# Making the low parts of a split fp32 product with TensorE and ScalarE instead of GpSimd, beside a VectorE recurrence

## What was changed

GpSimd no longer splits anything. A high part is now a ScalarE copy in pieces of 512 columns; TensorE then forms the low part in PSUM as `I @ whole - I @ high`, where the first matmul is a plain fp32 one, with the identity scaled by the weights' gains (`dg`) or by ETA (`eI`) where the weights are scaled; ScalarE copies it out. There are 16 such pieces. The low part of the small correction table `KT` goes from GpSimd to VectorE, between the two recurrences. The second halves of the two gathers are issued by GpSimd instead of ScalarE, with semaphores of their own. The orders of PSUM banks, and of the first corrections, change with it.

```diff
             def _(pool):
...
-                def split_rows(i):
-                    n = slice(SPLIT[i] * 512, SPLIT[i] * 512 + 512)
-                    pool.tensor_copy(hi[:, :, n], g.XT[:, :, n]).then_inc(split_high, 1)
-                    pool.wait_ge(split_high, i + 1)
-                    pool.tensor_tensor(lo[:, :, n], g.XT[:, :, n], hi[:, :, n].bitcast(F32), ALU.subtract).then_inc(split_ready, 1)
-                split_rows(0)
-                pool.wait_ge(kt_made, 4)
-                for k in range(KD):
-                    pool.wait_ge(wh_ready, k + 1)
-                    pool.tensor_scalar(w.w_qkv[:, k, :], w.w_qkv[:, k, :], w.g2[:, k:k + 1], None, ALU.mult).then_inc(w_scaled, 1)
-                    pool.wait_ge(w_scaled, k + 1)
-                    pool.tensor_tensor(l_qkv[:, k, :], w.w_qkv[:, k, :], h_qkv[:, k, :].bitcast(F32), ALU.subtract).then_inc(wl_ready, 1)
...
-                    pool.tensor_tensor(KT[64:CK, n], KF[64:CK, n], KT[64:CK, n].bitcast(F32), ALU.subtract).then_inc(kl_ready, 1)
-                    pool.wait_ge(kl_ready, c + 1)
-                split_rows(2)
-                split_rows(3)
+                pool.wait_ge(ones_ready, 2)
+                pool.wait_ge(mm_ready, 1)
+                gather_matrices(pool, 1)
+                pool.wait_ge(ia_ready, 1)
+                spread_start(pool, 1)
...
             def _(pe):
...
+                def rest(n, out, eye, whole, high):
+                    if n >= 6:
+                        pe.wait_ge(rest_kept, n - 5)
+                    pe.matmul(out, eye, whole, start=True, stop=False)
+                    pe.wait_ge(high_ready, n + 1)
+                    pe.matmul(out, nI[:, :], high, start=False, stop=True).then_inc(rest_ready, 1)
...
+                for kd in range(KD):
+                    rows_rest(0, kd)
                 pe.wait_ge(w_loaded, W_ALL)
+                for k in range(KD):
+                    for c in range(3):
+                        weights_rest(k, c)
                 pe.wait_ge(ak_ready, 6)
+                pe.wait_ge(rest_kept, 8)
...
-                for n in range(16):
+                for n in range(8):
                     raw(n)
+                pe.wait_ge(raw_kept, 8)
+                for c in range(2):
+                    out_rest(c)
+                for kd in range(KD):
+                    rows_rest(1, kd)
+                wait_rows(pe, 0)
+                for n in range(8, 16):
+                    raw(n)
+                pe.wait_ge(raw_kept, 16)
+                for i in range(2, 4):
+                    for kd in range(KD):
+                        rows_rest(i, kd)
...
             def _(act):
...
+                act.wait_ge(potT_ready, 1)
+                act.wait_ge(ch_loaded, 64)
+                high_rows(0)
                 for k in range(KD):
-                    act.activation(h_qkv[:, k, :], w.w_qkv[:, k, :], ACT.Copy, scale=w.g2[:, k:k + 1]).then_inc(wh_ready, 1)
-                act.activation(h_out[:, :, :], w.w_out, ACT.Copy, scale=ETA).then_inc(wh_ready, 1)
+                    for c in range(3):
+                        n = slice(512 * c, 512 * c + 512)
+                        act.activation(h_qkv[:, k, n], w.w_qkv[:, k, n], ACT.Copy, scale=w.g2[:, k:k + 1]).then_inc(high_ready, 1)
+                low_rows(0)
+                for k in range(KD):
+                    for c in range(3):
+                        keep_rest(WEIGHTS + 3 * k + c, l_qkv[:, k, 512 * c:512 * c + 512])
...
-                for n in range(3):
+                high_rows(1)
+                for n in range(8):
                     keep_raw(n)
-                act.wait_ge(ones_ready, 2)
-                act.wait_ge(mm_ready, 1)
-                gather_matrices(act, 1)
-                for n in range(3, 14):
+                for c in range(2):
+                    keep_rest(OUT + c, l_out[:, 2 * c:2 * c + 2, :].rearrange("p q d -> p (q d)"))
+                low_rows(1)
+                high_rows(2)
+                high_rows(3)
+                for n in range(8, 16):
                     keep_raw(n)
-                act.wait_ge(ia_ready, 1)
-                spread_start(act, 1)
-                for n in range(14, 16):
-                    keep_raw(n)
+                low_rows(2)
+                low_rows(3)
...
             def _(dve):
...
                 dve.sem_inc(mm_ready, 1)
-                dve.wait_ge(q_loaded, 64)
+                for c in range(4):
+                    n = slice(512 * c, min(512 * c + 512, 3 * NP * P + D))
+                    dve.wait_ge(kh_ready, c + 1)
+                    dve.tensor_tensor(KT[64:CK, n], KF[64:CK, n], KT[64:CK, n].bitcast(F32), ALU.subtract).then_inc(kl_ready, 1)
+                dve.wait_ge(q_loaded, 32)
+                dve.wait_ge(q_loaded2, 32)
```

More of the change, by code:

```diff
@@ L2467, in mixer_core @@
             AK, S3, e6 = eb("AK", [P, KD, CK]), eb("S3", [3, CK]), eb("e6", [1, CK])
+            dg, eI = eb("dg", [P, KD, P]), eb("eI", [P, P])
+            nI = early.enter_context(nc.sbuf_tensor("h_nI", [P, P], F32R))
             KF = eb("KF", [CK, 3 * NP * P + D])
@@ L2497, in mixer_core @@
             sem(n) for n in ("wt_turned", "wt_copied", "mu_summed", "mu_ready", "cen_ready", "pr_ready", "gram_summed", "gram_ready"))
[L2498 to L2501, removed]
+        ak_in, ak_ready, kt_made, kh_ready, kf_ready, kl_ready, late2_loaded = (
+            sem(n) for n in ("ak_in", "ak_ready", "kt_made", "kh_ready", "kf_ready", "kl_ready", "late2_loaded"))
+        eyes_ready, wh_ready, high_ready, rest_ready, rest_kept = (
+            sem(n) for n in ("eyes_ready", "wh_ready", "high_ready", "rest_ready", "rest_kept"))
         masks_ready, dots_ready, e_step, e_ready, ct_clear = (
@@ L2510, in mixer_core @@
             sem(n) for n in ("ch_loaded", "potT_ready", "sp_in", "sp_out", "gamma_ready"))
-        ones_ready, mm_ready, q_loaded, ia_ready, a0_loaded, aa_ready, b2_loaded = (
-            sem(n) for n in ("ones_ready", "mm_ready", "q_loaded", "ia_ready", "a0_loaded", "aa_ready", "b2_loaded"))
+        ones_ready, mm_ready, q_loaded, q_loaded2, ia_ready, a0_loaded, a0_loaded2, aa_ready, b2_loaded = (
+            sem(n) for n in ("ones_ready", "mm_ready", "q_loaded", "q_loaded2", "ia_ready", "a0_loaded", "a0_loaded2", "aa_ready",
+                             "b2_loaded"))
         lc_ready, lb_ready, lc_copied, eb_ready, lag_ready, ks_in, dm_out = (
@@ L2535, in gather_matrices @@
                 q.dma_start(Q[32 * half + b:32 * half + b + 1, :, :, :, :].rearrange("a c x y z -> a c (x y z)"),
-                            MM[lo_:lo_ + NC, :, :, :].rearrange("p x y z -> p (x y z)")).then_inc(q_loaded, 16)
+                            MM[lo_:lo_ + NC, :, :, :].rearrange("p x y z -> p (x y z)")).then_inc(q_loaded2 if half else q_loaded, 16)
         def spread_start(q, half):
@@ L2540, in spread_start, with rest_of_rows, wait_rows @@
                 lo_ = 64 * half + NC * b
[L2541 to L2547, removed]
+                q.dma_start(A0[lo_:lo_ + NC, :], IA[32 * half + b:32 * half + b + 1, :, :]).then_inc(a0_loaded2 if half else a0_loaded, 16)
+        ROWS = (1, 0, 2, 3)
+        FIRST_ROWS, WEIGHTS, OUT, LATER_ROWS = 0, 2, 8, 10
+        BANKS = (1, 2, 4, 5, 6, 7)
+        FIX = (1, 0, 3, 4)
+        def rest_of_rows(i, kd):
+            return FIRST_ROWS + kd if i == 0 else LATER_ROWS + 2 * (i - 1) + kd
+        def wait_rows(eng, j):
+            eng.wait_ge(rest_kept, rest_of_rows(ROWS.index(j), 1) + 1)
         def wait_group(eng, j):
@@ L2612, in _ @@
                 pool.memset(Q[:, :, :, :, :], 0.0).then_inc(ones_ready, 1)
-                pool.wait_ge(ch_loaded, 64)
-                pool.wait_ge(potT_ready, 1)
-                def split_rows(i):
-                    n = slice(SPLIT[i] * 512, SPLIT[i] * 512 + 512)
-                    pool.tensor_copy(hi[:, :, n], g.XT[:, :, n]).then_inc(split_high, 1)
-                    pool.wait_ge(split_high, i + 1)
-                    pool.tensor_tensor(lo[:, :, n], g.XT[:, :, n], hi[:, :, n].bitcast(F32), ALU.subtract).then_inc(split_ready, 1)
-                split_rows(0)
-                pool.wait_ge(kt_made, 4)
-                for k in range(KD):
-                    pool.wait_ge(wh_ready, k + 1)
-                    pool.tensor_scalar(w.w_qkv[:, k, :], w.w_qkv[:, k, :], w.g2[:, k:k + 1], None, ALU.mult).then_inc(w_scaled, 1)
-                    pool.wait_ge(w_scaled, k + 1)
-                    pool.tensor_tensor(l_qkv[:, k, :], w.w_qkv[:, k, :], h_qkv[:, k, :].bitcast(F32), ALU.subtract).then_inc(wl_ready, 1)
                 pool.wait_ge(lc_copied, 3)
                 pool.tensor_tensor(x.lt[:, :], Lt[:, :], Lc[:, :], ALU.subtract).then_inc(ks_in, 1)
[L2632 to L2636, removed]
                 pool.wait_ge(dots_ready, 1)
@@ L2758, in _, with rest_bank, rows_rest @@
                 ins.then_inc(potT_ready, 1)
+                def rest(n, out, eye, whole, high):
[4 more added lines that the diff above has]
```

(133 more changed lines are left out.)

## What the kernel has to compute

```python
xn = layernorm(x, ln1_g, ln1_b)
V, gamma = ...                      # two columns of xn @ w_pot + b_pot, gamma through softplus
feats = bk_core_diag(V, gamma)      # diagonal of the inverse of a tridiagonal matrix
x = x + feats @ w_bk + b_bk
xn2 = layernorm(x, ln2_g, ln2_b)
qkv = (xn2 @ w_qkv + b_qkv).reshape(b, n, 3, H, HD)
heb = hebbian_scan(q, k, v, gamma)
x = x + heb @ w_out + b_out
x = x + gelu(layernorm(x, ln3_g, ln3_b) @ w_ff1 + b_ff1) @ w_ff2 + b_ff2

def bk_core_diag(V, gamma):         # forward and backward continued fractions
    d = complex(V + 2, -gamma)      # a_1 = d_1, a_i = d_i - 1 / a_(i-1)
    a = cf_scan(d); b = cf_scan(d[:, ::-1])[:, ::-1]
    return 1 / (a + b - d)
```

## Baseline

| | before |
|---|---|
| measured time, median of 3 | 1797.05 us (1795.94 to 1800.14) |
| profiled execution, its own time | 1798.94 us |
| span of that profile | 1796.1 us |
| mean granted TensorE clock | 0.909 of full speed |
| busy in 832.9 to 884.6 us of the span | VectorE 49.1 us, GpSimd 38.9, TensorE 24.8, ScalarE 17.6 |
| busy in 884.6 to 924.5 us | VectorE 28.3 us, GpSimd 0.0, TensorE 16.5, ScalarE 7.1 |

### One profiled run, no edit

One profiled execution on the slowest core, in us unless ns is written; L12 is line 12 of the kernel. 1 busy time (PEld: TensorE's weight loads), 2 busy tenths in 40 slices (PEclk: granted clock), 3 DMA queues, 4 the chain that ended last, 5 costly groups with the idle time before them and its releaser, 6 DMA issues. The chain is left out here.

```text
span 1796.1 us, 29697 instructions
## 1 busy us (share of the span) xinstructions
PE 1481.0 (82%) x10654; PEld 1227.7 (68%) x10654; DVE 1083.9 (60%) x2112; ACT 887.3 (49%) x1577; POOL 984.6 (55%) x783
## 2 busy tenths in 40 slices
PE   5888889899977878947549998888584999999994
PEld 2566567587845667944438888885473888888883
DVE  6777879689967855447876446347937432232323
ACT  5798797899834644626202235446333422322231
POOL 0599698899936808926411116102531629594771
PEclk8899999899988988978769999998796999999997
DMA  3001001011030055421000000002005623142144
GB/s 133 24 25 48 24 25 48 24 49 48 25 109 1 2 188 180 179 71 69 0 1 1 25 1 1 1 23 74 1 25 174 197 60 117 59 145 94 57 153 164
DMA packets 54131, 118.79 MB, mean 66 GB/s; under 512 B 14130, under 2 KB 34998, under 8 KB 46568
## 3 DMA queue, kind: packets, MB, share of 16 engines
q1 hardware_dynamic: 45192, 83.98, 13.7%
q0 software_dynamic: 8448, 32.91, 5.6%
q10 hardware_dynamic: 352, 0.02, 0.0%
HBM read 92.39 MB, written 24.43 MB: 65 GB/s over the span
## 5 line engine op out<-in xcount | busy, mean ns | idle before, releaser
L878 POOL TENSOR_TENSOR HC<-H,CB 128x512 f32<-128x512 f32 x256 | 320.9, 1277 | 77.1 <-DVE H L786 63.4
L604 ACT ACTIVATE UT<-DTXT,BT 128x512 f32<-128x512 f32 x256 | 181.9, 712 | 28.3 <-PE ps L452 27.9
L452 PE MATMUL ps<-ident,UT 128*128 128x128 f32 x1024 | 166.9, 289 | 28.5 <-DVE H L786 16.6
L452 PEld LDWEIGHTS ps<-ident,UT 128*128 128x128 f32 x1024 | 124.3, 147 | 89.8 <-DVE H L786 40.8
L614 ACT ACTIVATE dA<-DT,nA 128x512 f32<-128x512 f32 x256 | 181.7, 712 | 3.4 <-DVE H L786 3.3
L786 DVE TENSOR_TENSOR_SCAN H<-dA,ps 128x512 f32<-128x512 f32 x128 | 152.4, 1212 | 45.1 <-PE ps L452 37.0
L786 DVE TENSOR_TENSOR_SCAN H<-dA,HL,ps 128x512 f32<-128x512 f32 x128 | 157.4, 1267 | 25.7 <-PE ps L452 17.6
L461 PE MATMUL ps<-ident,HC 128*128 128x128 f32 x1024 | 158.2, 282 | 11.2 <-POOL HC L878 9.4
L2323 DVE TENSOR_TENSOR f_XN<-f_XN,ps 128x1024 f32<-128x1024 f32 x39 | 47.7, 1222 | 154.5 <-PE ps L160 154.5
L461 PEld LDWEIGHTS ps<-ident,HC 128*128 128x128 f32 x1024 | 123.0, 146 | 19.0 <-POOL HC L878 18.7
L158 PE MATMUL ps<-f_W,f_DIT 128*128 x312 | 127.9, 410 | 1.9 <-issue 1.9
(11 more groups left out here) (626 smaller groups left out, 4196.7 us busy)
## 6 DMA issues: line engine op xcount, KB each, us to landing
CB<-m_c_rows SPq DMA_DIRECT2D x16, 1024.0 KB, 4.7
f_w<-in_f_w SPq DMA_DIRECT2D x16, 1024.0 KB, 5.2
f_stage<-in_f_w POOLq DMA_DIRECT2D x15, 1024.0 KB, 5.1
f_stage<-in_f_w SPq DMA_DIRECT2D x9, 1024.0 KB, 7.4
f_xn_rows<-f_XN SPq DMA_DIRECT2D x8, 512.0 KB, 11.7
f_W<-f_y_rows SPq DMA_DIRECT2D x4, 1024.0 KB, 8.7
f_rows_in<-f_DI SPq DMA_DIRECT2D x23, 128.0 KB, 2.2
f_DI<-f_rows_in SPq DMA_DIRECT2D x23, 128.0 KB, 2.2
```

The source lines that it names most:

```text
L452: ins = pe.transpose(PS[4 + G % UR][:, t * P:(t + 1) * P], UT[:, n % 2, t, c * P:(c + 1) * P], g.ident[:, :])
L604: act.activation(UT[:, N % 2, t, :], DTXT[:, k % 2, t, :], ACT.Copy, scale=BT[:, k % 2, t, n:n + 1]).then_inc(ut_ready, 1)
L878: pool.tensor_tensor(HC[:, y, :], H[:, s, :], CB[:, n // 4 % CR, n % 4, :], ALU.mult).then_inc(hc_ready, 1)
```

## Measured

The kernel now needs 1.5% less time.

| | before | after |
|---|---|---|
| measured time, median of 4 beside each other | 1798.6 us (1795.9 to 1801.9) | 1770.4 us (1768.5 to 1774.1) |
| ratio after to before | | 0.9845, 95% interval 0.982 to 0.987 |
| span of the profile | 1796.1 us | 1768.0 us |
| mixing stage in the profile, first GpSimd scaling to the next stage's first GpSimd operation | 401.0 us | 379.2 us |
| all other stages in the profile (span less that) | 1395.1 us | 1388.8 us |

What follows compares the result with a forecast made beforehand. VectorE's recurrence was taken to bound the kernel where the change acts: 24.8 us off the steps and about 3 off the rescaling, less added table and gather costs, together about -25 us, giving 1771 us, range 1765 to 1783.

Steps and rivals of the forecast that it cites:

- 24.8 in the three groups of step operations: VectorE's 32 steps: 96 operations at 0.22 us take 21.1 us instead of 45.9 once GpSimd splits nothing.
- 3 in the rescaling: VectorE's rescaling between the step groups: about 3 us less, an estimate by the same ratio as the groups.
- small operations are held up by large ones on the same memory: VectorE's steps: a 0.22 us operation takes 3.27 us when begun 0.04 us behind a 4.17 us GpSimd operation.
- the low part of the correction table and the two gathers from GpSimd's queue: Added on VectorE's path: four table low parts, about 2 us, half hidden behind a gather; perhaps 1 us per gather.
- 25 were forecast: VectorE's path to the diagonal: savings in steps and rescaling, less the added table and gather costs, together about -25 us.
- TensorE and ScalarE to be done about when the diagonal is: End of VectorE's recurrence: both finish their added work about then, with a few us of risk that they come last.
- 16 times 1.3: TensorE's 16 low parts: an fp32 matmul of about 1 us plus its fp32r partner, 1.3 us each, 20 us in all.
- the rival that they would cost twice 20 us: TensorE and ScalarE, passing 16 pieces at the lower clock, end long after the diagonal: about 1801 us; chance of slower 0.03.
- TensorE's 21.41 us of idle time behind ScalarE's gather: One TensorE idle stretch behind ScalarE's gather issue; it goes, since GpSimd issues that gather now.

## Looking back

### Why the prediction was right, and where a step of it was off

**The main cause.** VectorE's 32 steps of tiny two-input operations were held up by GpSimd's reading operations beside them. They took 51.8 us before and 23.5 us after, 28.3 us less, and an operation of 0.22 us took 3.27 us where it started behind a GpSimd scaling of 4.17 us. Putting idle GpSimd reads of about 34 us back beside the steps stretched them to 42.7 us and brought the time back up to 1791.4 us, against 1796.7 for the old kernel beside it; memsets in the place of these reads left them at 24.7 us, with GpSimd busy for 23.3 us beside them; leaving GpSimd's splits out of the old kernel, with no work moved to another engine, gave 28.2 us and 1775.5 us. The prediction put this at about 28 us, 24.8 in the three groups of step operations and 3 in the rescaling, and said that small operations are held up by large ones on the same memory: that step was right. The three groups gave 24.6 us (45.9 to 21.3) and the rescaling 3.5 (4.2 to 0.7).

**What kind of GpSimd operation holds VectorE up.** The prediction spoke of large GpSimd operations in general. The memsets show that it is narrower: the three step operations stayed at 215 to 223 ns beside memsets and stood at 310 to 571 ns beside copies, scalings and subtractions, while the rescaling by a per-partition factor was slowed by memsets too, 642 ns against 230, and so was a copy ahead of the steps, 0.90 us against 0.19. By the Trainium skill, SBUF — State Buffer, section Who interferes with whom, a VectorE instruction with two SBUF inputs contends with a GpSimd instruction that reads SBUF, "not with one that only writes it", and copies and scalings of VectorE can enter a two-port mode that contends with GpSimd. These runs agree on both: 222 ns beside memsets for the operation with two inputs, 642 ns for the scaling.

**What the change adds to VectorE's chain.** The prediction put the low part of the correction table and the two gathers from GpSimd's queue at about 3 us. They cost less than 1: the table's 2.22 us lie within the gather's latency, so that 3.03 us pass between the end of the steps and the gathered data against 2.85 before, and the second gather made VectorE wait 2.97 us against 2.42. From the first step to the diagonal VectorE needs 61.2 us (829.21 to 890.44) against 88.7 (832.88 to 921.60): 27.5 us less, where 25 were forecast.

**The step that missed.** The prediction expected TensorE and ScalarE to be done about when the diagonal is, with the risk of a few us. They come clearly last: VectorE waits 7.46 us for TensorE, where before TensorE waited 4.03 us for VectorE. The price of the low parts wasn't the reason. Twelve of the 16 took TensorE about 1.09 us each at a granted clock of 1.00 of full speed, three about 2.1 at 0.50, and one 1.6 between the two: some 21 us in all, where 16 times 1.3 had been forecast. So the rival that they would cost twice 20 us didn't come about either. What the sum left out is where they stand. The last four low parts and their copies stand between the last query and key product and the values of the first tile, and with these four left out VectorE's wait fell from 7.40 to 1.70 us and the mixing stage by 7.4 us. So of 27.5 us that VectorE's chain gave, the stage kept 21.8. The prediction argued from idle time that would be filled; but what counts is when the filled chain ends, and it now has 61.2 us from the first step to the diagonal where it had 88.7.

**The idle stretches of TensorE.** The prediction named TensorE's 21.41 us of idle time behind ScalarE's gather as room for the new products, and not as time to be won. That was right: with only the gathers moved out of ScalarE's queue, the old kernel lost these stretches and took 1800.3 us against 1796.7, and TensorE then stood 46.15 us in front of the diagonal.

**The total.** 1771 us was forecast and 1770.4 measured, against 1798.6 beside it. Part of that closeness is luck: the mixing stage gave 21.8 us where 25 or so were forecast, and the other stages were 6.3 us shorter in the two profiles. Of these, 3.4 us lie ahead of the mixing stage, and they are chance: the changed kernel alone took 802.8 us for that part in one profile and 806.5 in another. The 2.9 us behind the stage may not be. In eight profiles that part takes 588.7 to 589.4 us in the three kernels in which GpSimd's reads run beside most of the steps, and 583.2 to 586.8 us in the five others. Why is not shown. Measured once more, the changed kernel gained 23.0 us (1773.6 against 1796.6), with the stage at 378.9 us. So the change is worth the 22 us of the stage, and perhaps 2 to 3 us behind it.

### What to carry to other kernels

A chain of tiny VectorE operations with two inputs from SBUF should run without GpSimd operations that read SBUF beside it; look for single operations at ten times their usual time (2.19 us for 0.22) and for a GpSimd operation that runs beside them. Writes alone (memsets) did no harm to such operations here, but they slowed VectorE's scalings and copies, and a DMA that VectorE waits for shouldn't be queued on GpSimd behind them (13.9 us of waiting). When such a load moves to other engines, order it by what the chain's end needs first, and leave what is needed later until after it: the last four low parts, which only later tiles use, cost here about 6 of the 27 us that were won. That is known from leaving them out; moving them behind the first tile was not tried.

### What was not expected of the hardware

Memsets on GpSimd, about 1 us each for 128x1024, don't touch a VectorE operation with two inputs (222 ns beside them), while a subtraction of 2.35 us holds the same operation for all but the first 0.2 us of its length (2.19 us). A scaling of 2.85 us held it for only 1.04 us.
